# Softmax sums from columns of ones, keys spread by GpSimd, and a weight split moved between chunks

**Trace summary.** How to read it: one execution, slowest core, us unless ns; L and a number is a source line. 1 busy time by engine, 2 the same in 40 slices (tenths; PEclk the granted TensorE clock), 3 DMA queues, 4 the chain that set the end, 5 groups by cost and what they waited for, 6 DMA issues and landing times.

```text
span 1426.8 us, 22018 instructions
## 1 busy us (share of the span) xinstructions
PE 1258.8 (88%) x7042; PEld 919.4 (64%) x7042; DVE 641.1 (45%) x1521; ACT 575.1 (40%) x1138; POOL 432.8 (30%) x372
## 2 busy tenths in 40 slices
PE   5989997788887499999879999997999999999990
PEld 5977885444443388888768888885555555555550
DVE  3465544777776354576756222221222222222224
ACT  0115553644542255544433222221444444444443
POOL 1343350433423133523004771000233333333330
PEclk9998998999997799999969999998999999999995
DMA  8390000000000200000002543203322222222226
GB/s 302 128 270 4 1 1 0 1 1 1 0 1 1 81 1 0 1 1 2 1 0 104 212 156 90 89 11 113 71 40 43 41 40 39 43 42 39 40 34 182
DMA packets 55750, 79.54 MB, mean 56 GB/s; under 512 B 5472, under 2 KB 49792, under 8 KB 52480
## 3 DMA queue, kind: packets, MB, share of 16 engines
q1 hardware_dynamic: 38528, 56.58, 12.5%
q0 software_dynamic: 14624, 14.36, 6.7%
q10 hardware_dynamic: 2528, 7.62, 1.6%
HBM read 50.03 MB, written 28.51 MB: 55 GB/s over the span
## 4 chain that ended last, share of the span: by engine, by line
PE 59%; DVE 13%; ACT 4%; DMA 2%; issue 2%; SPq 0%; POOL 0%; ACTq 0%; DVEq 0%; POOLq 0%
PE PS L1081 10%; PE PS L1029 9%; PE PS L1103 8%; PE PS L1089 6%; PE PS L1040 5%; PE PS L699 4%; PE PS L711 2%; PE PS L1096 2%; PE PS L714 2%; PE PS L809 1%; DVE mem L1568 1%; PE PS L772 1%; DVE mem L1592 1%; DVE mem L1595 1%; PE PS L952 1%
## 5 line engine op out<-in xcount | busy, mean ns | idle before, releaser
L2118 POOL DMA_INDIRECT acc_rows<-mem x79 | 123.5, 1563 | 405.9 <-DVE mem L1904 342.3
L1895 DVE TENSOR_TENSOR mem<-mem,PS 128x512 f32<-128x512 f32 x79 | 54.3, 687 | 300.1 <-ACT mem L1410 300.1
L1081 PE MATMUL PS<-mem 128*128 x316 | 164.1, 601 | 5.2 <-ACT mem L1400 5.2
L1029 PE MATMUL PS<-rows_split,shared_split 128*128 128x512 f32 x640 | 165.0, 407 | 1.8 <-DVE rows_split L538 1.3
L1103 PEld LDWEIGHTS PS<-mem 128*128 128x128 f32 x632 | 100.6, 190 | 60.9 <-issue 60.9
L1029 PEld LDWEIGHTS PS<-rows_split,shared_split 128*128 128x128 f32 x640 | 120.5, 191 | 24.4 <-issue 2.2
L699 PE MATMUL PS<-x_split,ff_split 128*128 128x512 f32 x480 | 129.1, 401 | 2.1 <-issue 2.1
L1526 DVE TENSOR_TENSOR ff_inner<-mem,ff_inner 128x512 fp32r<-128x512 f32 x96 | 79.0, 825 | 109.5 <-ACT ff_inner L1201 109.5
L1103 PE MATMUL PS<-mem 128*128 x632 | 124.0, 339 | 0.8 <-ACT mem L1405 0.8
L1405 ACT COPY mem<-PS 128x512 f32<-128x512 f32 x79 | 46.3, 586 | 169.8 <-PE PS L1096 169.8
L1198 ACT ACTIVATE mem<-PS,mem 128x512 f32<-128x512 f32 x96 | 66.2, 690 | 115.3 <-PE PS L699 97.3
(11 more groups left out here) (285 smaller groups left out, 2242.8 us busy)
## 6 DMA issues: line engine op xcount, KB each, us to landing
mem<-in_experts SPq DMA_DIRECT2D x12, 1152.0 KB, 9.0
mem<-in_patches SPq DMA_DIRECT2D x8, 1536.0 KB, 7.2
sorted_rows<-mem SPq DMA_DIRECT2D x1, 7742.0 KB, 33.6
mem<-sorted_rows SPq DMA_DIRECT2D x79, 98.0 KB, 1.9
mem<-in_experts ACTq DMA_DIRECT2D x4, 1152.0 KB, 8.7
acc_rows<-mem SPq DMA_DIRECT2D x8, 384.0 KB, 2.9
mem<-acc_rows SPq DMA_DIRECT2D x8, 384.0 KB, 7.0
out_dram<-mem SPq DMA_DIRECT2D x8, 384.0 KB, 2.6
```

Source lines behind the costliest of these rows:

```text
L1029: mm = pe.matmul(PS[:, 2 + 2 * (m % 2) + g, :], shs[:, w, g, P * m:P * m + P], sx[:, b, x, :], start=i == 0, stop=i == 4)
L1081: pe.matmul(PS[:, 2 * g + b, :], exT[:, b, 0, :], mem[:, bass.ds(w + MI * g, MI)], start=True, stop=False)
L1895: dve.tensor_tensor(eg[:, b, :], esil[:, b, :], PS[:, 2 + b, :], ALU.mult).then_inc(e_g.sem, 1)
L2118: pool.indirect_dma_start(ACC, bass.IndirectOffsetOnAxis(ap=tokidx[:, b:b + 1], axis=0), ey[:, b, :], None, compute_op=ALU.add).then_inc(e ...
```

**Timings so far.**

| | us |
|---|---|
| median of 3 runs | 1430.1 |
| profiled execution | 1428.68 |
| span of its trace | 1426.8 |
| PE / DVE / ACT / POOL busy | 1258.8 / 641.1 / 575.1 / 432.8 |

**Computes.**

```python
# tokens: patches of 16 x 16 -> D = 192, 64 tokens per image, 64 images, 12 heads of 16
def sparse_attn(y):                       # the first attention, WIN = N = 64
    qkv = (y @ qkv_w + qkv_b).reshape(B, nW, WIN, 3, NH, dh)
    q, k, v = (qkv[:, :, :, 0], qkv[:, :, :, 1], qkv[:, :, :, 2])
    scores = jnp.einsum('bwqhd,bwkhd->bwhqk', q, k) * dh ** (-0.5)
    a = jax.nn.softmax(scores, axis=-1)
    o = jnp.einsum('bwhqk,bwkhd->bwqhd', a, v).reshape(B, N, D)
    return o @ proj_w + proj_b
identity = x
x = ff(x)
x = sparse_attn(x)
x = x + identity
identity = x
x = ff(x)                                 # gelu(y @ ff1 + b1) @ ff2 + b2
x = x + identity
# then: one-head attention with group weights, layernorm, 16 experts (top 2)
# and a shared expert, layernorm
```

**Patch.** The weights are no longer normalised before they are transposed. The value buffer gets two columns of ones for each pair of heads, so that the product with the values, now with queries on the partitions, also gives the sums; VectorE takes their reciprocals and multiplies the products with them, TensorE turns the result back, and ScalarE copies it. The key tails go from VectorE to ScalarE. ScalarE now writes the main keys once, and GpSimd spreads them under the mask. The split of the shared weights is done in 8 pieces between chunks of the second feed-forward. TensorE's part:

```diff
+        VW = 2 * DH + 2
...
-        vbd = work(2 * IPT * D, b=2, i=IPT)
+        vbd = work(2 * IPT * NH // 2 * VW, b=2, i=IPT, g=NH // 2)
...
+        kraw, heads_out = YT[:, 0, 0:TT], YT[:, 0, TT:TT + D]
...
-                for u in (WQ, WK, WQK):
-                    pe.wait_ge(*win_item(i, b, u).drained())
+                if p == 0:
+                    for u in (WQ, WQK):
+                        pe.wait_ge(*win_item(i, b, u).drained())
+                    pe.wait_ge(w_kb.sem, w_kb.done(2 * i + b))
                 pe.wait_ge(w_sub.sem, w_sub.done(pair - 1))
                 for part in range(2):
...
-                pe.wait_ge(w_norm.sem, w_norm.done(pair))
+                pe.wait_ge(w_exp.sem, w_exp.done(pair))
...
+                pe.wait_ge(w_norm.sem, w_norm.done(pair - 1))
...
-                for r in range(2):
-                    img = 2 * p + r
-                    for hp in range(NH // 2):
-                        o = 32 * (hp % 4)
-                        mm = pe.matmul(PS[o:o + 32, 4 + hp // 4, WIN * img:WIN * img + WIN],
-                                       vbd[:, b, img, 32 * hp:32 * hp + 32],
+                for hp in range(NH // 2):
+                    for r in range(2):
+                        mm = pe.matmul(PS[WIN * r:WIN * r + WIN, 4, VW * hp:VW * hp + VW],
                                        ETb[:, p % 2, P * hp + WIN * r:P * hp + WIN * r + WIN],
-                                       start=True, stop=True)
+                                       vbd[:, b, 2 * p + r, hp, :], start=True, stop=True)
                 mm.then_inc(w_pv.sem, 1)
+
+            def win_turn_heads(i, b, p):
+                pair = 4 * (2 * i + b) + p
+                pe.wait_ge(w_norm.sem, w_norm.done(pair))
+                pe.wait_ge(w_o.sem, w_o.done(pair - 1))
+                pe.transpose(PS[:, 5, 0:P], heads_out[:, 0:DM], ident)
+                pe.transpose(PS[0:DT, 5, P:2 * P], heads_out[:, DM:D], ident).then_inc(w_ot.sem, 1)
 
             def win_proj(i, b, u, ending=False):
                 if u == 0:
-                    pe.wait_ge(w_o.sem, w_o.done(2 * i + b))
+                    pe.wait_ge(w_o.sem, w_o.done(4 * (2 * i + b) + 3))
                 item = win_item_proj(i, b, u, ending)
...
                 win_scores(i, b, 0)
                 if not first:
                     win_turn(*before, 3)
+                    win_turn_heads(*before, 2)
                 if more:
                     win_qk(*behind, 0)
...
+                if not first:
+                    win_turn_heads(*before, 3)
                 if more:
                     win_qk(*behind, 2)
                 if first:
@@ -840,8 +855,10 @@
                 win_values(i, b, 1)
                 if not first:
                     win_proj(*before, 1, not more)
+                win_turn_heads(i, b, 0)
                 win_scores(i, b, 3)
                 win_turn(i, b, 2)
+                win_turn_heads(i, b, 1)
                 if more:
                     win_v(*behind, 0)
                 win_values(i, b, 2)
@@ -867,7 +884,9 @@
             win_tile(NT // 2 - 1, 0)
             win_tile(NT // 2 - 1, 1, more=False)
             win_turn(NT // 2 - 1, 1, 3)
```

ScalarE's part:

```diff
@@ -1214,12 +1233,28 @@
                 act.copy(ETb[:, p % 2, 0:512], PS[:, 2, :]).then_inc(w_et.sem, 1)
                 act.copy(ETb[:, p % 2, 512:], PS[:, 3, 0:NH * WIN - 512]).then_inc(w_et.sem, 1)
 
-            def win_heads(i, b):
-                t = 2 * i + b
-                act.wait_ge(w_pv.sem, w_pv.done(4 * t + 3))
+            def win_heads(i, b, p):
+                pair = 4 * (2 * i + b) + p
+                act.wait_ge(w_ot.sem, w_ot.done(pair))
                 for k in range(2):
-                    act.activation(oT[0:KROWS[k], k, :], PS[0:KROWS[k], 4 + k, :], ACT.Identity,
+                    act.activation(oT[0:KROWS[k], k, P * p:P * p + P], PS[0:KROWS[k], 5, P * k:P * k + P], ACT.Identity,
                                    bias=bc("v", k, KROWS[k])).then_inc(w_o.sem, 1)
+
+            def win_tails(i, b, ops):
+
+                item = win_item(i, b, WQK)
+                act.wait_ge(*item.filled())
+                for op in ops:
+                    if op == 0:
+                        ins = act.activation(qT[DT:P, b, 1, :], PS[0:DT, item.bank, :], ACT.Identity,
+                                             bias=qbias2[0:DT, 0:1], scale=float(DH) ** -0.5)
+                    else:
+                        mine = DT // DH + op - 1
+                        ins = act.activation(kbd[DT:P, b, :, HM + op - 1, :],
+                                             PS[DT:P, item.bank, :].rearrange("p (i n) -> p i n", i=IPT), ACT.Identity,
+                                             bias=kbias2[DT:P, op - 1:op], scale=kmask[DT:P, mine:mine + 1])
+                if ops[-1] == NH - HM:
+                    ins.then_inc(item.drain.sem, 1)
 
             def win_q_main(i, b):
                 item = win_item(i, b, WQ)
@@ -1227,15 +1262,12 @@
                 act.activation(qT[:, b, 0, :], PS[:, item.bank, :], ACT.Identity, bias=qbias[:, 0:1],
                                scale=float(DH) ** -0.5).then_inc(item.drain.sem, 1)
 
-            def win_k_main(i, b, heads):
+            def win_k_main(i, b):
 
                 item = win_item(i, b, WK)
                 act.wait_ge(*item.filled())
-                for h in heads:
-                    ins = act.activation(kbd[:, b, :, h, :], PS[:, item.bank, :].rearrange("p (i n) -> p i n", i=IPT),
-                                         ACT.Identity, bias=kbias[:, h:h + 1], scale=kmask[:, h:h + 1])
-                if heads[-1] == HM - 1:
-                    ins.then_inc(item.drain.sem, 1)
+                act.activation(kraw, PS[:, item.bank, :], ACT.Identity, bias=bcols[:, _B["qk"]][:, 1:2])\
+                    .then_inc(item.drain.sem, 1)
 
...
@@ -1243,28 +1275,37 @@
                 if not first:
                     win_turned(4 * t - 1, 3)
                 win_exp(4 * t, 0)
+                if not first:
+                    win_heads(*before, 2)
                 if more:
                     win_q_main(*behind)
-                if not first:
-                    win_heads(*before)
-                if more:
-                    win_k_main(*behind, range(0, HM // 2))
+                    win_k_main(*behind)
+                if first:
+                    win_skip(act, *behind, WK)
                 win_turned(4 * t, 0)
                 win_exp(4 * t + 1, 1)
+                if not first:
+                    win_heads(*before, 3)
                 if more:
-                    win_k_main(*behind, range(HM // 2, HM))
-                if first:
-                    win_skip(act, *behind, WK)
+                    win_tails(*behind, range(0, 3))
                 win_turned(4 * t + 1, 1)
                 win_exp(4 * t + 2, 2)
+                if more:
+                    win_tails(*behind, range(3, NH - HM + 1))
+                if first:
+                    win_skip(act, *behind, WQK)
+                win_heads(i, b, 0)
                 win_turned(4 * t + 2, 2)
                 win_exp(4 * t + 3, 3)
-
-            act.wait_ge(consts_ready, 5)
+                win_heads(i, b, 1)
+
+            act.wait_ge(consts_ready, 7)
             act.wait_ge(ffs[0]["down"].sem, ffs[0]["down"].done(FC * NT - 1))
             win_q_main(0, 0)
-            win_k_main(0, 0, range(HM))
+            win_k_main(0, 0)
             win_skip(act, 0, 0, WK)
+            win_tails(0, 0, range(NH - HM + 1))
+            win_skip(act, 0, 0, WQK)
             win_tile_act(0, 0, first=True)
             win_tile_act(0, 1)
             with act.Fori(1, NT // 2 - 1) as i:
```

VectorE's and GpSimd's parts:

```diff
@@ -1545,31 +1590,17 @@
                 dve.wait_ge(n.sem, n.done(t))
                 dve.tensor_tensor(tail, PS[DT:P, 2 * b + 1, :], tail, ALU.add).then_inc(s["out"].sem, 1)
 
-            def ff_banks(s, residual):
+            def ff_banks(s, residual, between=None):
                 for n in range(FC * NT):
                     ff_low(s, n)
+                    if between and n % 2 == 0 and 2 * FC <= n < 2 * FC + 16:
+                        between(n // 2 - FC)
                     if n > FC and n % FC == 1:
                         ff_out(s, n // FC - 1, residual)
                 ff_out(s, last, residual)
 
             ff_banks(ffs[0], False)
...
@@ -1596,11 +1627,16 @@
                                   mx12[:, p % 2, :].unsqueeze(2).broadcast_to([P, NH, WIN]), ALU.subtract)\
                     .then_inc(w_sub.sem, 1)
 
-            def win_sum(pair, p):
-                dve.wait_ge(w_exp.sem, w_exp.done(pair))
-                dve.tensor_reduce(sm12[:, p % 2, :], heads(E[:, p % 2, :]), AX, ALU.add).then_inc(w_sum.sem, 1)
-                dve.wait_ge(w_sum.sem, w_sum.done(pair))
-                dve.reciprocal(sm12[:, p % 2, :], sm12[:, p % 2, :]).then_inc(w_rs.sem, 1)
+            def win_norm_heads(pair, p):
```

(152 more changed lines are left out.)

**Effect.** Faster: a run takes 2.4% less time than it did.

The changed kernel takes 1395.05 us (median of 4 runs, 1392.39 to 1401.25) against 1429.68 us for the kernel before (median of 4 runs, 1428.04 to 1432.14): a ratio of 0.9763, 95% interval 0.9727 to 0.9798. The forecast was 1404 us, between 1390 and 1416.

The account below looks back on a forecast made before the run. Bounds: TensorE idling 17.39 us for the second feed-forward's split weights, and the attention tile's cross-engine chain. 1430 - 16 (split) - 10 (tiles) = 1404 us, with about 3 won in the last tile and 3 lost at the start; range 1390 to 1416.

Parts of the forecast that it names:

- The split: Second feed-forward's start: splitting shared weights between chunks removes almost all of TensorE's 17.39 us gap; 16 us taken off.
- A steady tile of 25 us, paced by TensorE: First attention: a tile falls from 26.33 to some 25 us, TensorE setting the pace; 1.3 us for each of 8 tiles, 10 us.
- The forecast's own terms: First attention, TensorE per tile: busy about 22.5 us before, plus about 1.2 us for eight small transposes.
- The step from 23.7 to 25: First attention: after those TensorE terms, the prediction simply said TensorE sets the pace at some 25 us a tile.
- The reason given for it: First attention: no engine is full; a 26.33 us tile runs on a chain through sums (0.95), tails (1.55 for two), normalising (1.47).
- the 3.9 us of VectorE's time a tile: First attention: key tails leaving VectorE, 5 x 0.78 us, part of about 7.7 us a tile taken off it.
- The start: First attention's start: spreading the first keys on GpSimd and writing the ones cost about 3 us.
- The last tile: First attention's last tile: may give 3 us more.
- a bare chain: First attention's last tile: described as a bare chain, the ground for its possible 3 us gain.
- The way to a slower kernel: First attention: single values bank and tails ahead of ScalarE's copies add 3 us a tile, 24 in all: 1438 us; slower, chance 0.02.

**Why the forecast was right, and where it was off.**

The forecast took 26 us off 1430 (1404 us); measured were 34.6 us (1429.68 to 1395.05 us). The main cause of the outcome is two waits of TensorE that went: 24.3 us in the first attention, ahead of the transposes, for weights that GpSimd had not normalised yet, and 17.4 us ahead of the second feed-forward, for a split of weights that it did not need. That is 41.7 us; against it stand 5.2 us at the attention's start, and TensorE has more to do in each tile.

- **The split, forecast 16 us: right.** From the end of the last projection to the first down product it took 22.0 us before and takes 6.0 after. With the split alone put back whole the kernel took 1414.41 us, and TensorE stood 15.70 us again. Another 1.5 us came in the feed-forward itself: after such a wait TensorE ran at a lower clock for a while (0.58 in 6 us where the split was put back), five products taking 2.33 us in place of 1.32.
- **A steady tile of 25 us, paced by TensorE: right in the size, and in part by luck.** It is 24.80 us after 26.33, with TensorE busy 23.8 us of it (22.0 before). The forecast's own terms, 22.5 us and 1.2 for eight small transposes, make 23.7, and that is met because two errors cancel: the 22.5 was 0.5 too high, and the product with the values, which became dearer by 0.9 us a tile (21.4 to 28.6 us over 8 tiles), was left out. The step from 23.7 to 25 was given no reason; what fills it is one chain that still stops TensorE for 1.0 us once a tile. The chain of waits of the changed kernel shows it (start, us, what):

```profile
410.06 0.97 DVE mem L1623
...
411.06 0.97 DVE mem L1626
...
412.05 0.84 ACT mem L1228
...
412.92 1.45 ACT mem L1253 x2
...
414.41 1.93 PE PS L821 x4
```

Maximum, shift, exponential and the last two key tails on ScalarE stand one behind the other, and only then has the ring's bank been emptied for the second half of the projection.
- **The reason given for it: half right.** The forecast put the tile's time down to a chain through the sums, the key tails and the normalising. Without sums and normalising the tile became shorter: with only the late multiplication kept and all key work as before, a tile takes 24.67 us and the kernel 1390.93 us. Taking the tails off VectorE did not help: with them alone back there a tile takes 24.67 us and the kernel 1393.96 us. They stayed in the chain wherever they ran: for the bank that they empty TensorE waited 1.2 us in a tile of the kernel before, 1.0 with the tails on ScalarE, and 0.9 with them back on VectorE. So the 3.9 us of VectorE's time a tile that the forecast counted as help bought nothing.
- **The start, forecast at 3 us lost: too little.** From the first query product to the first maximum it went from 15.4 to 20.6 us. GpSimd spreads the first keys in eight steps of 1.56 us, and the first scores wait for them (timeline of the changed kernel):

```profile
238.93 12.38 POOL L2050 TENSOR_SCALAR mem<-mem 128x512 f32<-128x512 f32 x8 [5.29 <-ACTq L501]
...
251.60 3.02 PE L780 MATMUL PS<-mem 128*64 128x512 f32 x8 [7.26 <-POOL mem L2050]
```

With the keys spread by ScalarE and VectorE, and the rest of the change kept, this stretch took 15.3 us. The longer zeroing and the ones ahead of it are 0.8 us more.
- **The last tile, forecast at 3 us won: the largest miss.** It won 9.0 us. The step that failed is "a bare chain": only the chain's length was counted. With no next tile to prepare, TensorE stood between its products, and its granted clock fell to 0.50 in two stretches of 6 us, so that its own links of the chain took longer: eight products of scores 3.02 us where they take 1.66 at 1.00, the last projection 5.62 where the changed kernel takes 3.85. When the kernel before was given idle products there, its last tile took 31.0 us in place of 35.2: 4.2 us were clock. The other 4.8 us are put down to the shorter chain by subtraction. In the changed kernel's last tile the granted clock stays at 1.00, with TensorE busy from 3.49 to 5.74 us of each 6. That is not assured: with the key tails alone back on VectorE the waits at the end of this tile are the same, yet there the clock was 0.58, and the last tile took 29.1 us in place of 26.2. The first tile, which has no tile before it to finish, won 4.3 us where a steady tile wins 1.5; that was not sized at all. TensorE was busy 18.7 of its 25.5 us and is busy 19.9 of 21.2, so there too it is idle time that went.
- **The way to a slower kernel did not come.** It had the single bank for values, and the tails ahead of ScalarE's copies, cost 3 us a tile. TensorE's waits for the normalised heads come to 0.8 us in the whole stage. The tails on ScalarE make it wait 6.3 us for the projection, but on VectorE they had made it wait 7.1.

**What to carry to other kernels.**

Normalise a softmax after the product with the values, with the sums from columns of ones, where the matrix engine waits for normalised weights: here that alone made the attention's gain, and moving the key work between engines on top of it made none. Work that waits for a load belongs behind the first work that does not need it, here in pieces between the engine's other work. Where a stage runs out and the matrix engine stands between short products, count its clock as well as its chain, and before a slower engine is given work that is hidden in the steady state, look at the first round, where it is not.

**What the runs showed of the hardware that was not expected.**

- Adding products that nobody reads shortened the last tile from 35.2 to 31.0 us, and the kernel took 0.9935 of its time: the granted clock there stayed at 1.00 where it had been at 0.50, the lower of the two levels (1.2 and 2.4 GHz), after TensorE had stood between short products. The Trainium skill's page "TensorE: Matmul & The Clock Gate", Part 1, says that the clock is throttled by default and that activity releases it, and gives an idle and a busy level; the 0.50 and 1.00 of these rows agree, and that products nobody reads serve as activity is what this run adds. In two of the kernels TensorE's work in the last tile starts at the same times to 0.05 us up to the final transposes; one ended the tile at 1.00 and the other at 0.58, so one trace does not fix what the clock will be.
- GpSimd's multiplication of 128x512 numbers by one column took 1563 ns, its copy of 128x512 to the rounded type 613 ns and its subtraction of two such tiles 1276 ns; ScalarE spread one head of the same keys in some 690 ns. The Trainium skill's page "GPSIMD Engine Reference", section 4.1, puts operations with two inputs at about twice VectorE's time and those with one input at about line rate. The copy at half the subtraction's time fits that; this multiplication, dearer than the subtraction, does not. Whether the column, or the result's stretches of 64 in a wider row, makes it was not tried.
- A drain cut into pieces costs more in all: ScalarE's copy with a bias out of PSUM took 356 ns for 128x128 and 351 ns for 64x128, and 688 ns for 128x512. A quarter of the columns took half of the time.
